# A recommender tower on one core: the first of eight passes in another order

### What is the reference?

```python
e = jnp.stack([tbl_0[ids[:, 0]], ..., tbl_25[ids[:, 25]]], axis=1)   # 2048 x 26 x 128
T = jnp.concatenate([r_dense[:, None, :], e], axis=1)                # 27 vectors
Z = jnp.einsum('bnd,bmd->bnm', T, T)
z = Z[:, iu0, iu1]                                                   # upper triangle, 351 products
h = jnp.concatenate([z, r_dense], axis=1)                            # 479 columns
h = jnp.maximum(h @ W_top1 + b_top1, 0.0)
h = jnp.maximum(h @ W_top2 + b_top2, 0.0)
y = h @ W_top3
```

### What was edited?

In pass 0 the one-hot of table t goes to another of the three buffers, so that buffer 0 was last read by look 7, buffer 1 by look 8 and buffer 2 by look 9 (before: 9, 7 and 8). On VectorE the first one-hot of pass 1 goes ahead of the first weight's low part, and the second one behind two evictions instead of between them. ScalarE splits the first weight between looks 8 and 9 instead of behind look 9. The sync engine issues the first four table loads with only the ids of tables 1 and 2 among them; the two dense tiles, the indices of tile 1 and the ids of tables 3 and 4 come behind the fourth.

```diff
--- before.py
+++ after.py
@@ -261,9 +261,13 @@
 
         ZU = TILES * UNITS // 2
 
+        def slot_of(i, t):
+
+            return (t + (BUFS - NT) % BUFS) % BUFS if i_is(i, 0) else t % BUFS
+
         def last_in(i, t):
 
-            return max(x for x in range(NT) if x % BUFS == t % BUFS)
+            return max(x for x in range(NT) if slot_of(i, x) == t % BUFS)
 
         block = ctx.enter_context(nc.Block())
 
@@ -314,12 +318,13 @@
                 if n == 0:
                     for t in range(1, BUFS):
                         load_ids_wide(0, t)
-                elif n == 1:
+                elif n == len(stage) - 1:
+                    load_ids_wide(0, BUFS)
+                    load_idx(0, 1)
                     load_dense(0, 0)
-                    load_tile(0, 1)
-                elif n == 2:
-                    for t in range(BUFS, SLOTS):
+                    for t in range(BUFS + 1, SLOTS):
                         load_ids_wide(0, t)
+                    load_dense(0, 1)
                 elif len(stage) <= n < len(stage) + NT - SLOTS:
                     load_ids_wide(0, n - len(stage) + SLOTS)
 
@@ -485,7 +490,7 @@
                 elif not i_is(i, 0):
                     dve.wait_ge(ring_full, fill_number(i - 1, ("look", last_in(i - 1, t))) + 1)
                 nc.vector.tensor_tensor(
-                    onehot[:, t % BUFS, :, :],
+                    onehot[:, slot_of(i, t), :, :],
                     ids_wide[:, t % SLOTS, :].unsqueeze(1).to_broadcast([P, TC, NS]),
                     row_of[:].unsqueeze(2).to_broadcast([P, TC, NS]),
                     ALU.is_equal).then_inc(onehot_made, 1)
@@ -538,8 +543,6 @@
                     if i_is(i, 0):
                         piece_to_lo(t)
                     make_onehot(i, t)
-                if i_is(i, 0):
-                    weight_to_lo(0)
                 if not i_is(i, 0):
                     split_zs(i, 0)
                     split_zs(i, 1)
@@ -547,15 +550,18 @@
                     make_onehot(i + 1, 0)
                 if mlp and not last:
                     split_h1(i, 0)
+                if i_is(i, 0):
+                    weight_to_lo(0)
                 take_z(dve, nc.vector.tensor_copy, 0, i, 0, 0)
                 if i_is(i, 0):
                     weight_to_lo(1)
-                if not last:
+                if not last and not i_is(i, 0):
                     make_onehot(i + 1, 1)
                 if mlp and not last:
                     split_h1(i, 1)
                 take_z(dve, nc.vector.tensor_copy, 0, i, 0, 2)
                 if i_is(i, 0):
+                    make_onehot(i + 1, 1)
                     weight_to_lo(2)
                 if not last:
                     make_onehot(i + 1, 2)
@@ -721,13 +727,14 @@
                         take_turns(i, 0, TURNS_AFTER[t])
                     if i_is(i, 0) and BUFS + t < len(PIECES):
                         piece_to_hi(BUFS + t)
+                    if i_is(i, 0) and t == NT - 2:
+                        weight_to_hi(0)
                     if not i_is(i, 0) and t in SPLIT_AFTER:
                         split_zs(i, SPLIT_AFTER.index(t))
                 early = mlp and not last
                 if early:
                     take_l1(i, 0)
                 if i_is(i, 0):
-                    weight_to_hi(0)
                     act.wait_ge(piece_lo, 2 * NT)
                 take_z(act, nc.scalar.copy, 1, i, 0, 1)
                 if early:
@@ -796,7 +803,7 @@
                 for c in range(TC):
                     kk = min(P, ROWS[t] - c * P)
                     for h in range(2):
-                        last = nc.tensor.matmul(ps[:, 0:NS], table[0:kk, t, h, c, :], onehot[0:kk, t % BUFS, c, :],
+                        last = nc.tensor.matmul(ps[:, 0:NS], table[0:kk, t, h, c, :], onehot[0:kk, slot_of(i, t), c, :],
                                                 start=(c == 0 and h == 0), stop=(c == TC - 1 and h == 1))
                 last.then_inc(ring_full, 1)
 
```

### Where does the old version spend its time?

One profiled execution on the slowest core, in us unless ns is written; L12 is line 12 of the kernel. 1 busy time (PEld: TensorE's weight loads), 2 busy tenths in 40 slices (PEclk: granted clock), 3 DMA queues, 4 the chain that ended last, 5 costly groups with the idle time before them and its releaser, 6 DMA issues.

```text
span 369.6 us, 10817 instructions
## 1 busy us (share of the span) xinstructions
PE 329.9 (89%) x4208; PEld 314.8 (85%) x4208; DVE 237.9 (64%) x194; ACT 174.4 (47%) x307; POOL 246.9 (67%) x270
## 2 busy tenths in 40 slices
PE   0767667999999999999999999989999999998676
PEld 0756557989899999999899989989899989988475
DVE  4799687976479554967198646948297747922011
ACT  3689356462535544554347253544346253553213
POOL 5777777777777777777777777767777777711200
PEclk9989999999999999999999999999999999999969
DMA  5995656767466645757764425546574556602300
GB/s 156 303 303 144 166 152 139 178 131 109 94 165 142 98 109 142 161 106 102 100 184 126 121 69 156 147 93 107 122 164 124 114 86 187 127 20 66 90 7 0
DMA packets 42640, 47.23 MB, mean 128 GB/s; under 512 B 21148, under 2 KB 34996, under 8 KB 42622
## 3 DMA queue, kind: packets, MB, share of 16 engines
q1 hardware_dynamic: 34222, 29.89, 37.2%
q0 software_dynamic: 8384, 17.09, 17.1%
q10 hardware_dynamic: 16, 0.01, 0.0%
HBM read 38.09 MB, written 8.86 MB: 127 GB/s over the span
## 4 chain that ended last, share of the span: by engine, by line
PE 68%; SPq 9%; ACT 9%; DMA 7%; issue 4%; DVE 2%; ACTq 0%; DVEq 0%
PE ring L799 29%; PE zps L813 14%; PE ring L819 6%; PE ring L788 6%; PE ring L820 5%; PE ring L821 5%; SPq L247 4%; DMA bounce<-zb 4%; SPq L255 3%; ACT xt L609 2%; DMA zb<-tbl 2%; ACT xt L620 2%; PE ring L879 2%; DMA zs<-bounce 2%; ACT table L692 1%
## 5 line engine op out<-in xcount | busy, mean ns | idle before, releaser
L434 POOL DMA_INDIRECT emb<-tbl,idx x256 | 242.4, 947 | 81.1 <-issue 75.6
L487 DVE TENSOR_TENSOR onehot<-ids_wide,row_of 128x2048 fp32r<-128x2048 int32 x80 | 179.5, 2281 | 31.6 <-DMA ids_wide<-ids_rows 17.8
L799 PE MATMUL ring<-onehot,table 128*128 128x256 f32 (+1 forms) x1280 | 164.1, 288 | 19.6 <-DVE table L528 11.3
L799 PEld LDWEIGHTS ring<-onehot,table 128*128 128x128 f32 (+1 forms) x1280 | 158.4, 195 | 21.2 <-issue 11.9
L620 ACT COPY xt<-ring 128x256 f32<-128x256 f32 x80 | 54.8, 691 | 71.6 <-PE ring L799 67.1
L813 PEld LDWEIGHTS zps<-xt 128*54 128x54 f32 x2048 | 53.8, 130 | 13.8 <-DVE zb L473 3.5
L813 PE MATMUL zps<-xt 128*54 128x54 f32 x2048 | 57.8, 214 | 7.5 <-DVE zb L473 3.2
L473 DVE COPY zb<-zps 118x432 f32<-118x432 f32 x32 | 19.3, 603 | 41.6 <-PE zps L813 41.6
L609 ACT COPY xt<-ring 128x512 f32<-128x512 f32 (+1 forms) x80 | 44.7, 646 | 0.4
L819 PE MATMUL ring<-zs_hi,w_hi 117*128 117x256 f32 (+2 forms) x128 | 38.8, 303 | 6.7 <-DVE zs_lo L520 6.7
L820 PE MATMUL ring<-zs_lo,w_hi 117*128 117x256 f32 (+2 forms) x128 | 37.5, 293 | 0.0
(11 more groups left out here) (50 smaller groups left out, 176.4 us busy)
## 6 DMA issues: line engine op xcount, KB each, us to landing
ids_wide<-ids_rows SPq DMA_DIRECT2D x80, 128.0 KB
bounce<-zb SPq DMA_DIRECT2D x32, 182.2 KB
emb<-tbl,idx POOLq DMA_INDIRECT x256
zb<-tbl SPq DMA_DIRECT2D x7, 448.0 KB
bounce<-zb SPq DMA_DIRECT2D x30, 87.8 KB
zs<-bounce SPq DMA_DIRECT2D x84, 27.0 KB
zs<-tbl SPq DMA_DIRECT2D x3, 448.0 KB
emb<-dense SPq DMA_DIRECT2D x16, 64.0 KB
```

The costliest lines, as they stand in the source:

```text
L434: pool.indirect_dma_start(emb[:, k, x, :], None, tables[f], bass.IndirectOffsetOnAxis(ap=idx[:, k, f:f + 1].bitcast(U32), axis=0),).then_i ...
L487: nc.vector.tensor_tensor(onehot[:, t % BUFS, :, :], ids_wide[:, t % SLOTS, :].unsqueeze(1).to_broadcast([P, TC, NS]), row_of[:].unsqueeze ...
L799: last = nc.tensor.matmul(ps[:, 0:NS], table[0:kk, t, h, c, :], onehot[0:kk, t % BUFS, c, :], start=(c == 0 and h == 0), stop=(c == TC - 1 ...
```

### How fast was the old version?

| | |
|---|---|
| time, median of 3 runs | 371.48 us |
| profiled execution: time, span | 371.44 us, 369.6 us |
| PE matmul busy | 329.9 us (89%) |
| VectorE busy | 237.9 us (64%) |
| ScalarE busy | 174.4 us (47%) |
| GpSimd busy | 246.9 us (67%) |
| mean granted TensorE clock | 0.986 of full |

### What did the forecast say?

TensorE's chain of waits was taken as the bound, so pass 0 savings shift all that follows: 1.5 us from loads plus 2.5 us from evictions, 371.48 - 4.0 = 367.5 us, range 365.0 to 370.3 in 8 of 10 cases.

### What happened to the run time?

New time over old: 0.9861, so faster.

The kernel takes 366.55 us, the median of 4 runs (364.3 to 368.42), against 371.52 us before on the same chip: a ratio of 0.9861 with a 95% interval of 0.9817 to 0.9904, or 5.2 us (3.6 to 6.8). The profiled execution took 367.99 us; its span is 366.0 us, 3.6 us under the 369.6 us of before. The ratios leave out runs that are over 1.5% longer than the fastest of the same kernel.

What follows compares the result with a forecast made beforehand.

Steps and rivals of the forecast that it cites:

- The evictions: End of pass 0: first one-hot fits into VectorE's idle time, first weight ready before look 9 ends, eviction follows at once: 2.5 us.
- the weight splits behind shift as a whole: After the first weight: later splits alternate between ScalarE and VectorE and should all move earlier together, within the 2.5 us.
- The loads: Start of pass 0: fourth table lands some 2 to 3 us earlier, ScalarE reaches it near 15.9 us: 1.5 us.
- this wait: Each pass: returning products, under 1 us of TensorE waiting in pass 1, might meet more gathers; with other risks, near 373 us.
- The bound by the gathers: GpSimd's 256 gathers end near 324 us, last transposes at 332.5 us: some 6 us can be saved before they bind.

Runs made afterwards that it cites:

- both fillings: Kernel before plus idle TensorE transposes ahead of looks 3, 7, 8 and 9 of pass 0: 11, 5, 3, 3 (370.55 us) or 24, 12, 9, 9 (372.66 us).
- the first filling: Kernel before plus 11, 5, 3 and 3 idle TensorE transposes ahead of looks 3, 7, 8 and 9 of pass 0: 370.55 us, ratio 1.0003.

### Why was the prediction right, and which terms were off?

The main cause is the stretch on VectorE between the last look of pass 0 (a table lookup by a matmul with a one-hot matrix, which VectorE makes) and the first eviction of products. Before, VectorE idled 4.03 us for the first weight, spent 0.69 us on its low part and 2.27 us on the next pass's first one-hot, and only then took the finished products, while TensorE waited 2.67 us. After, the one-hot is made while the last look runs, the low part is done at 45.3 us, before there are products to take, and TensorE does not wait. This takes 1.91 us from TensorE's way to pass 1 (14.68 to 12.77 us from the first products) and 2.76 us from the way to the first store of products (17.74 to 14.98 us). With the loads put back and only this order changed the kernel took 368.81 us, 3.1 us (1.6 to 4.6) less by its ratio. With only the loads changed it took 368.99 us, 2.7 us (1.4 to 4.0) less, so the times alone do not tell the two halves apart. The traces do, 1.91 us for the order against 0.79 us for the loads, and so do the runs whose mean granted TensorE clock was alike (0.984 to 0.988 of full speed), with median spans of 365.2 us for the order and 366.8 us for the loads against 367.6 us before.

**The evictions were put at 2.5 us.** They measured 2.76 us to the store and 1.91 us to TensorE's first look of pass 1. The argument, that the weight splits behind shift as a whole, holds for the stores alone. VectorE now waits 2.00 us for ScalarE's split of the second weight, which comes behind ScalarE's own eviction, and works without a break from there; TensorE, which reaches tile 1 earlier, waits 1.39 us instead of 0.53 for an eviction. With the early split of the first weight alone, and with the rotation and the first one-hot alone, TensorE gained the same 1.91 us, because this next bound is the same in both.

**The loads were put at 1.5 us, and this term was too large.** Look 9 starts 0.79 us earlier in the first trace of the change and 1.03 us earlier with only the loads changed. The prediction moved the fourth table forward by putting dense tiles and ids behind it, and left the other tables where they were. But the second table was taken up at 11.35 us instead of 10.64 and the third at 13.82 instead of 13.22, each after a wait for its transfer; that the fourth table's transfer, now closer behind, is what delayed them was not tested. ScalarE took up the fourth at 16.25 us, not at the 15.9 us of the prediction (before: 17.28): by then the bound was its own work ahead of it, and no longer the transfer.

**A gain was left out.** In the kernel before, TensorE waited 0.95 us in pass 1 for the products that came back through HBM; the prediction named this wait only as a risk. In the change's trace it is gone: the stores went forward by 3.55 us, TensorE by only 2.70. So layer 1 of pass 1 starts 3.58 us earlier (83.22 to 79.64 us). Of these 3.58 us, 0.79 come from the looks and 1.91 from the evictions, and the 0.88 that are left from this wait; the span ends 3.6 us earlier.

**The bound by the gathers was rightly read as out of reach.** The prediction had some 6 us to save before GpSimd's gathers would bind. They fill GpSimd as before, the last one starts at 322.50 us, and TensorE's last transposes follow at 327.00 us without a wait for them. How far they are from binding was not measured to the microsecond; it is 2.2 us or more, since in the change with idle transposes added these transposes ran 2.30 us after the start of the last gather without waiting, here 4.50 us.

**The sum of 4.0 us gave 367.5 us; 366.55 us were measured**, inside the range. That the sum came this near is in part luck: the loads were put 0.7 us too high and the evictions 0.6 us too high for TensorE, and the wait that was left out gave 0.88 us back, so the first traces show 3.6 us. The medians say 5.0, with an interval that begins at 3.6. The other 1.4 us are explained in part. Runs of the kernel before at a mean granted clock of 0.984 to 0.988 have a median span of 367.6 us and those of the change 363.5 us, 4.1 us apart at like clocks; over all clocks it is 5.2 us, and in the kernel before the runs below 0.975 are 2.5 us longer than those from 0.984 on. So about 1 us of the gain, as an estimate, goes with the lower clock that the kernel before often has. A second trace of it shows where: pass 0 ended later still (first look of pass 1 at 64.50 instead of 60.98 us), with the clock at 0.50, the lower of the two levels, from 40 to 45 us.

That the clock is the cause is not shown. With idle transposes in the gaps of pass 0 the old order had a mean clock of 0.986 and still took 370.55 us (ratio 1.0003, 0.9969 to 1.0036, which leaves room for 1 us), and with more of them 372.66 us (1.0031, 1.0002 to 1.0059), while the change with such transposes took 365.02 us. What the added transposes themselves cost was not measured apart; at a like clock both fillings have a longer span than the kernel before, 368.2 and 370.95 against 367.6 us. What these runs exclude is that keeping TensorE busy with idle work, in the old order, brings the gain.

### What carries over to other kernels?

Where engines run their lists in order, look at the moment at which one engine's result lies finished and uncollected, and read what the collector did in the meantime: here 2.27 us of work for the next pass stood ahead of a 0.60 us eviction, and 4.03 us of idle time lay ahead of that. A buffer rotation that lets such work start two looks sooner, or the input of the work in between brought forward, close the same hole; each alone brought TensorE the full 1.91 us, so count such parts once and not as a sum, and look for the engine that binds next: here it was ScalarE, whose split of the second weight VectorE then waited for, 3.66 us after the first products whichever part had closed the hole. And when loads are put in another order, work out all of them again: here, with one moved forward, its neighbours came 0.6 to 0.7 us later. When medians gain more than the traces, compare runs at like granted clocks before looking for another mechanism: here 5.2 us became 4.1.

### What was not expected of the hardware?

The clock of TensorE in pass 0 differs between executions of the same program. In two traces of the kernel before it was 0.83 and 0.66 from 20 to 30 us, and 1.00 and 0.50 from 40 to 45 us. Ahead of look 3, in the first of these stretches, TensorE had stood idle for 3.48 and 3.73 us; over the 280 us of full passes, where TensorE hardly stops, it was 1.00 in both. The Trainium skill, "TensorE: Matmul & The Clock Gate" (Part 1), says that the number of matmuls at the slow clock varies between runs of one kernel; these two traces agree. What it costs a stage: in a trace with the clock at 0.50 from 40 to 45 us two looks from 40.57 us on took 6.04 us, where one takes 2.15 us at 1.00.

The mean duration of a matmul in the groups is no measure of a series of them. The page of the profile has 275 ns for a transpose, but 17 in a row took 2.13 us in the kernel before, and 11 added ones 1.36 us, or 124 ns each; the first filling was sized by the longer figure and came out at less than half.
